# Moving the output product to free columns of another PSUM bank and shifting the steps of the FFN and weight work

**Trace summary.** One profiled execution on the slowest core, in us unless ns is written; L12 is line 12 of the kernel. 1 busy time (PEld: TensorE's weight loads), 2 busy tenths in 40 slices (PEclk: granted clock), 3 DMA queues, 4 the chain that ended last, 5 costly groups with the idle time before them and its releaser, 6 DMA issues. The chain is left out here.

```text
span 5143.3 us, 131687 instructions
## 1 busy us (share of the span) xinstructions
PE 4691.1 (91%) x46304; PEld 3458.3 (67%) x46304; DVE 4340.6 (84%) x9857; ACT 3513.8 (68%) x11106; POOL 2698.4 (52%) x2522
## 2 busy tenths in 40 slices
PE   7999999997999999999999999999999999999996
PEld 4666666665677676766767667676766767676675
DVE  7888888887888888888888888888888888888886
ACT  3444444446777777777777777777777777777774
POOL 5555555555555555555555555555555555555552
PEclk9999999999999999999999999999999999999998
DMA  1000000002111121111211111111111111111111
GB/s 47 3 3 3 3 3 1 3 3 56 43 43 43 43 54 40 45 45 40 54 44 43 45 43 42 52 44 42 45 43 51 43 43 45 40 50 45 41 43 52
DMA packets 106090, 188.92 MB, mean 37 GB/s; under 512 B 20064, under 2 KB 26976, under 8 KB 105056
## 3 DMA queue, kind: packets, MB, share of 16 engines
q1 hardware_dynamic: 105440, 180.50, 13.3%
HBM read 25.23 MB, written 4.19 MB: 6 GB/s over the span
## 5 line engine op out<-in xcount | busy, mean ns | idle before, releaser
L1058 ACT ACTIVATE pr<-SB,nms,inv 128x96 f32<-128x96 f32 x3072 | 1280.7, 426 | 380.3 <-DVE nms L1228 376.9
L739 POOL TENSOR_TENSOR pr<-pr,rs 128x384 f32<-128x384 f32 x768 | 634.9, 827 | 1643.8 <-DVE rs L1237 1643.8
L723 POOL TENSOR_TENSOR rot<-rot,t 128x512 f32<-128x512 f32 x768 | 1031.3, 1343 | 5.2 <-DVE t L1149 5.2
L1024 ACT ACTIVATE sq<-Q 128x512 f32<-128x512 f32 x768 | 459.2, 598 | 483.0 <-PE Q L791 465.9
L789 PE MATMUL Q<-whi,xs_hi 128*128 128x512 f32 x1152 | 544.9, 473 | 190.6 <-DVE kT L1166 186.4
L1058 ACT ACTIVATION_READ_ACCUMULATOR pr<-SB,nms,inv 128x1 f32 x3072 | 610.7, 199 | 0.0
L1221 DVE TENSOR_REDUCE SB<-SB 128x4 f32<-128x384 f32 x768 | 432.1, 563 | 189.7 <-PE SB L819 182.3
L1147 DVE TENSOR_TENSOR rot<-Q,tab 128x512 f32<-128x512 f32 x768 | 531.0, 691 | 5.8 <-ACT sq L1024 4.6
L833 PE MATMUL OB<-prT,v 96*64 96x64 f32 x12288 | 527.3, 228 | 0.6 <-issue 0.6
L350 PE MATMUL OB<-probsT,vg 128*128 128x512 f32 x1024 | 525.8, 596 | 0.0
L1149 DVE TENSOR_TENSOR t<-Q,tab 128x512 f32<-128x512 f32 x768 | 522.4, 680 | 0.0
(11 more groups left out here) (147 smaller groups left out, 10207.4 us busy)
## 6 DMA issues: line engine op xcount, KB each, us to landing
v<-vt SPq DMA_DIRECT2D x384, 192.0 KB, 2.6
v<-vt SPq DMA_DIRECT2D x384, 128.0 KB, 2.4
v<-vt SPq DMA_DIRECT2D x288, 64.0 KB, 1.9
stage<-in_next SPq DMA_DIRECT2D x47, 224.0 KB, 3.0
v<-vz SPq DMA_DIRECT2D x96, 64.0 KB, 1.9
fw<-in_fw SPq DMA_DIRECT2D x6, 537.0 KB, 3.9
wo<-in_wo SPq DMA_DIRECT2D x6, 512.0 KB, 4.5
x_scratch<-x1s SPq DMA_DIRECT2D x8, 256.0 KB, 2.0
```

The costliest lines, as they stand in the source:

```text
L723: pool.tensor_tensor(rot[:, c, :], rot[:, c, :], t2[:, c % 2, :], ALU.add).then_inc(S["rot0"], 1)
L739: pool.tensor_tensor(pr[:, k % 2, :, :], pr[:, k % 2, :, :], rs[:, k % 2, :].unsqueeze(2).to_broadcast([P, 4, KEYS]), ALU.mult).then_inc(S ...
L1024: nc.scalar.activation(sq[:, c % 2, :], UNIT[c][:, :], ACT.Square).then_inc(S["sq"], 1)
L1058: nc.scalar.activation(pr[:, k % 2, unit, :], SH[:, h, j * KEYS:(j + 1) * KEYS], ACT.Exp, bias=nms[:, k % 2, unit:unit + 1], scale=inv[:, ...
```

**Timings so far.**

- time, median of 3: 5147.69 us (5147.48 to 5149.05)
- the profiled execution: 5145.12 us, span 5143.3 us
- busy, share of span: PE 91%, DVE 84%, ACT 68%, POOL 52%
- busy from 1400 to 5000 us: PE 3288, DVE 3092, ACT 2734, POOL 1909 of 3600 us
- granted TensorE clock there: 1.00

**Reference program.**

```python
# x: 8 sequences of 512 tokens, 128 features, float32
x = x + layernorm(talking_heads_attention(layernorm(x)))       # 16 heads of 8, once
y = layernorm(x)
for i in range(6):                                             # the sandwich's second half
    s = shift_tokens(y)                                        # features 64.. come from the token before
    q, k, v = split(s @ Wqkv[i])                               # 16 heads of 64
    q, k = rotary(l2norm(q) * q_scale[i]), rotary(l2norm(k) * k_scale[i])
    y = local_attention(q, k, v, window=32) @ Wo[i] + y
    z = layernorm(shift_tokens(y)) * g[i] + bln[i]
    a, gate = split(z @ W1[i] + b1[i])                         # 341 + 341 columns
    y = (a * gelu(gate)) @ W2[i] + b2[i] + y
x = x + layernorm(y)
```

**Modification.** Wo's product is written to columns 256 to 383 of bank OB (WB) and added to X from there, after the wait for the values of the step. The waits that ordered Wo and FFN in YB are taken out; the FFN's first product (step 3) now waits for the two input corrections of the next sequence. The gate products and their bias additions move from steps 6 to 8 and 7 to 9 to steps 7 to 9 and 8 to 10. The two input corrections move from steps 1, 2 to 2, 3; the high split from 6 to 3; the table product from 10 to 7; the low split from 8 to 11. The copy of the transposed probabilities in step 11 is done by VectorE in place of ScalarE, as it was in step 10 already.

```diff
+DVE_COPIES = (10, 11)
+        WB = OB[:, 256:256 + DIM]
...
                         pe.wait_ge(S["xlo"], base + 16)
-                        at_least(pe, S["xr"], base - 4)
...
                             pe.wait_ge(S["oev"], base + 4 * t)
-                            if k == 2 and (tail or last):
-                                pe.wait_ge(S["xw"], base - 16)
-                            elif k == 2 or (first and k == 6):
-                                pe.wait_ge(S["xlo"], base + 32)
-                            elif first:
-                                pe.wait_ge(S["xr"], base + 4 * (t - 1))
-                            else:
-                                pe.wait_ge(S[{6: "xnT", 10: "ge", 14: "u"}[k]], base)
...
-                                last_mm = pe.matmul(YB[:, 0:DIM], oTb[:, p, :], wo[...],
+                                last_mm = pe.matmul(WB, oTb[:, p, :], wo[...],
...
                         if k == 3:
                             pe.wait_ge(S["xr"], base)
+                            if tail or last:
+                                pe.wait_ge(S["xw"], base - 16)
+                            else:
+                                pe.wait_ge(S["xlo"], base + 32)
...
-                        elif k in (6, 7, 8):
-                            i = k - 6
+                        elif k in (7, 8, 9):
+                            i = k - 7
                             if i:
                                 pe.wait_ge(S["ge"], base - 16 + 4 * i)
-                            elif not tail:
-                                pe.wait_ge(S["xr"], base + 4)
-                            if i == 0:
+                            else:
                                 pe.wait_ge(S["w1l"], layer_of(it - 1) + 1)
                                 pe.wait_ge(S["xnl"], base)
                             hidden(i, HID, S["gate"])
...
-                            elif tail:
+                            else:
                                 pe.wait_ge(S["ge"], base)
-                            else:
-                                pe.wait_ge(S["xr"], base + 8)
                             hidden(i, 0, S["aa"])
                         elif k == 14:
-                            if not tail:
-                                pe.wait_ge(S["xr"], base + 12)
                             pe.wait_ge(S["u"], base)
... ScalarE
-                        if ... and k != 10:
+                        if ... and k not in DVE_COPIES:
... VectorE, between(): ahead of the maximum of step k
-                    if k in (1, 2) and not ends:
-                        shifted_low(base, k - 1)
-                    elif k == 6 and not ends:
+                    if k in (2, 3) and not ends:
+                        shifted_low(base, k - 2)
+                    if k == 3 and not ends:
                         split_high(it)
-                    elif k == 8 and not ends:
+                    elif k == 7 and not ends:
+                        split_table(it)
+                    elif k == 11 and not ends:
                         split_low(it)
-                    elif k == 10 and not ends:
-                        split_table(it)
...
-                    elif k in (7, 8, 9):
-                        i = k - 7
+                    elif k in (8, 9, 10):
+                        i = k - 8
... VectorE, end of step k
-                        if k % 4 == 2 and ...:
-                            dve.wait_ge(S["wo"], base + 4 * t)
-                            dve.tensor_tensor(xt, YB[:, 0:DIM].unsqueeze(1), xt, ALU.add).then_inc(S["xr"], 4)
-                        if k == 10 and not tail:
+                        if k in DVE_COPIES and not tail:
                             dve.wait_ge(S["pt"], base + k)
                             dve.wait_ge(S["av"], base + k - 2)
                             dve.tensor_copy(prT[:, (k + 1) % 2, :], PB[0:KEYS, :]).then_inc(S["pte"], 1)
                         if not (first and k < 2) and not (tail and k > 1):
                             dve.wait_ge(S["av"], base + k - 1)
+                        if k % 4 == 2 and ...:
+                            dve.wait_ge(S["wo"], base + 4 * t)
+                            dve.tensor_tensor(xt, WB.unsqueeze(1), xt, ALU.add).then_inc(S["xr"], 4)
+                        if not (first and k < 2) and not (tail and k > 1):
                             dve.tensor_copy(oTb[...], OB[:, 0:256]...).then_inc(S["oev"], 1)
```

More of the change, by code:

```diff
@@ L901, in body @@
                             for p in range(PAIRS):
-                                last_mm = pe.matmul(YB[:, 0:DIM], oTb[:, p, :], wo[:, layer % 2, p * DIM:(p + 1) * DIM],
+                                last_mm = pe.matmul(WB, oTb[:, p, :], wo[:, layer % 2, p * DIM:(p + 1) * DIM],
                                                     start=(p == 0), stop=(p == PAIRS - 1))
@@ L1068, in body @@
                             value_copy(it, t + 1, c // 2)
-                        if not (first and k == 0) and not (tail and k > 0) and k != 10:
+                        if not (first and k == 0) and not (tail and k > 0) and k not in DVE_COPIES:
                             act.wait_ge(S["pt"], base + k)
@@ L1241, in body @@
                                               ALU.subtract).then_inc(S["xnl"], 16)
-                        if k % 4 == 2 and not (first and t == 0) and not (tail and k > 2):
-                            tile, seq = ((TILES - 1, (it - 1) % BATCH) if k == 2 else (t - 1, it % BATCH))
-                            dve.wait_ge(S["wo"], base + 4 * t)
-                            xt = X[:, bass.ds(TILES * seq + tile, 1), :]
-                            dve.tensor_tensor(xt, YB[:, 0:DIM].unsqueeze(1), xt, ALU.add).then_inc(S["xr"], 4)
-                        if k == 10 and not tail:
+                        if k in DVE_COPIES and not tail:
                             dve.wait_ge(S["pt"], base + k)
@@ L1252, in body @@
                             dve.wait_ge(S["av"], base + k - 1)
+                        if k % 4 == 2 and not (first and t == 0) and not (tail and k > 2):
+                            tile, seq = ((TILES - 1, (it - 1) % BATCH) if k == 2 else (t - 1, it % BATCH))
+                            dve.wait_ge(S["wo"], base + 4 * t)
+                            xt = X[:, bass.ds(TILES * seq + tile, 1), :]
+                            dve.tensor_tensor(xt, WB.unsqueeze(1), xt, ALU.add).then_inc(S["xr"], 4)
+                        if not (first and k < 2) and not (tail and k > 1):
                             cc = (k + 2) % 4
```

**Effect.** The edit saved 1.7% of the run time.

The changed kernel took 5060.38 us (5058.74 to 5061.71), the kernel before 5148.36 us beside it: 88 us less, ratio 0.9829 with a 95% interval of 0.9812 to 0.9846.

What follows compares the result with a forecast made beforehand. Each step was taken as a TensorE-VectorE loop of about 4.3 us, with shared bank YB ordering the two long steps. Terms were summed as -1.05 us per iteration, over about 47 iterations -50 us: 5098 us, range 5062 to 5138.

Steps and rivals of the forecast that it cites:

- Step 6: Wo in its own columns and the gate product a step later let TensorE go straight on, saving 1.4 us per iteration.
- Step 7: The step after the long one loses a weight split from its end, saving an estimated 0.4 us per iteration.
- Step 14: The W2 products no longer wait for the add, saving only 0.19 us, entered as 0.2 in the sum.
- The copy on VectorE: Probability copy in step 11, behind a reciprocal that waited 1.87 us for ScalarE, lengthens that step in full: +0.6 us.
- steps 10 and 11: A further +0.1 us per iteration given back in these steps, listed apart from the probability copy's cost.
- Steps 1 to 3: Two pieces of work in one step and an add that now waits for the values cost +0.35 us.
- The strongest way to the other side: Gate product's 1.1 us moves to another VectorE wait; steps 6, 7 give 0.6 not 1.8; near 5160 us; slower: 0.09.

**Why the prediction was right in direction and too small.**

The forecast was 5098 us, 50 us less than before, with a range of 5062 to 5138 us; the result was 5060.38 us, 88 us less than 5148.36. An iteration is one sequence in one layer and has 16 steps, here counted from one of VectorE's maxima over the scores to the next; it went from 81.49 to 79.63 us. The main cause is the move of the gate products of the FFN by one step: applied alone to the kernel before it gave 77 us (5068.8 against 5145.7 us, ratio 0.9850), with Wo still in the shared bank and still waiting its 0.70 us.

- **Step 6, forecast -1.4 us: right, -1.41 us.** Before, TensorE's next projection and scores stood behind a gate product that waited for VectorE's X add, and VectorE then waited for those scores. After, VectorE's own queue sets the step; the forecast put the next maximum at 1461.3 instead of 1462.7, from a step that began at 1455.2, thus 6.1 us long, and it measured 6.13 us.
- **Why step 6 shortened, put down to both the bank and the order: only the order counts there.** With the gates moved alone, step 6 fell to 5.94 us. With the bank moved alone the kernel became slower, 5167.2 against 5145.7 us, ratio 1.0043: the two waits of step 6 joined into one of 1.66 us, and in 24 of 44 iterations step 6 took 8.34 to 8.93 us. In each of these 24, and in none of the others, the granted clock fell to 0.50 behind the wait.
- **Step 7, forecast -0.4 us: right, -0.37 us.** With the corrections and the weight work back in their old steps it went from 4.35 back to 4.70 us.
- **Step 14, forecast -0.19 us from the row's idle time: a little short, -0.28 us.** From the start of the values to the start of the W2 products it is 0.61 us instead of 0.87; the printed idle time of a pipelined engine understated the wait. This is what the bank move is worth once the gate products have moved, 0.28 us of 81.49. The difference of two other kernels gives 0.29: gates, bank and copy changed and the rest as before took 80.20 us per iteration, of which the copy is 0.60, against 79.89 with the gates alone.
- **The copy on VectorE, forecast +0.6 us, and steps 10 and 11 +0.1 us: right within 0.1, +0.61 us together.** The copy is all of it: without it steps 10 and 11 are as long as before, so the +0.1 was 0. With that one copy back on ScalarE the kernel took 5031.9 us, 114 us less than before instead of 88, and the wait for ScalarE's exponentials stayed 1.62 us.
- **Steps 1 to 3, forecast +0.35 us: the step that failed.** Steps 0 to 4 became 0.44 us shorter, a miss of 0.79 us per iteration, 37 us in all. The prediction charged two pieces of VectorE work in one step and an X add that now waits for the values. It put at nothing that the first input correction leaves its place ahead of the maximum of step 1, since it held that up to 0.7 us of VectorE work hardly lengthens a step of about 4.3 us. Without the correction step 0 took 3.60 us in place of 4.47. What counts is when VectorE copies the transposed keys of step 1 out of PSUM (kT): TensorE's projection of step 2 waits for that copy, and from the copy to the projection of step 4 it is 10.8 us in all eight kernels, with no idle time of TensorE behind that first projection. VectorE's delays inside the stretch, two pieces of work in step 3 and an X add that now waits 0.69 us for the values, vanish in slack; with one of the two pieces taken out of step 3 the time stayed (ratio 0.9831 against 0.9829). The first input correction stood ahead of the kT copy and now does not: the copy comes 5.96 instead of 6.38 us behind the maximum of step 0. With that correction alone put back there, the whole gain of these steps was lost: steps 0 to 4 at 24.32 us, the kernel at 5080.0 us.
- **The sum was also added wrong.** The terms as written give -0.95 us, not -1.05, so 5103 us, 5 us farther from what was measured.
- **The strongest way to the other side**, that the gate product only moves its time into a step where VectorE waits again, did not happen: with the gates moved alone, the step that received it stayed at 4.72 us.

The terms found by the runs add up: gates -1.60, bank -0.28, new places of the corrections and the weight work -0.57, copy +0.60 make -1.85 of the measured -1.86 us per iteration. The bank's term is the fall of step 14, the others are differences between kernels that differ in that part alone.

The X add now waits for the values because it reads the bank that they are written to. The Trainium skill, "PSUM — Partial Sum Buffer", section "PSUM bank collisions raise a hardware error", asks for semaphores by bank and quadrant and not by address, since disjoint columns of one bank still collide. The trace shows the wait that comes with obeying it, 0.69 us in step 2; no run here shows a collision.

**What to carry to other kernels.**

Where one engine feeds another and both run their instructions in the order of the program, as here, look for the instruction that waits for a late result while independent work that the late engine will need stands behind it, and move the waiting instruction behind that work; a separate buffer did not do it here. Before adding up delays, find for each stretch the engine whose chain has constant length between two events: work on the other engine inside the stretch is free as long as the length stays, and work ahead of its first event costs. A wait that is removed may only join the next one. Work moved to relieve a second engine should not be put on the engine that is waiting for it, behind that wait.

**What the runs showed of the hardware that was not expected.**

Two waits of TensorE that became one cost more here than both had. With Wo moved to the other bank and nothing else, and so 1.66 us of idle time in step 6, TensorE's granted clock went from 1.00 to 0.50 (2.4 to 1.2 GHz) in 24 of 44 iterations, for about 3 us in each. In these step 6 took 8.34 us or more, in the other 20, without a fall, mostly 7.39 us; the mean clock of that kernel was 0.982, against 0.991 in the kernel after. In the kernel before the same waits came as 0.70 and 0.83 us, with the Wo products between them, and the granted clock from 1400 to 4800 us was 1.00. The Trainium skill, "TensorE: Matmul & The Clock Gate", section "What's actually happening", has the same two levels and calls the lower one the idle state. The trace agrees on the levels, and that idle time comes ahead of the lower one. But both kinds of iteration have that idle time, 1.65 us or more; what decides between them was not tried.
